# The norms of six tiles of x in the kernel's head go from VectorE to ScalarE

### What is the reference?

```python
def _layernorm(x, axis=-1, eps=1e-05):
    m = jnp.mean(x, axis=axis, keepdims=True)
    v = jnp.var(x, axis=axis, keepdims=True)
    return (x - m) / jnp.sqrt(v + eps)
...
q = _split_heads(jnp.einsum('bnd,df->bnf', x, Wq))
kv = jnp.einsum('bmc,cf->bmf', context, Wkv)
k, v = jnp.split(kv, 2, axis=-1)
# a null key and a null value are put in front of k and v
attn = jax.nn.softmax(jnp.einsum('bhid,bhjd->bhij', q * scale, k), axis=-1)
out = jnp.einsum('bhij,bhjd->bhid', attn, v)
out = jnp.einsum('bnf,fd->bnd', out, Wout)      # then a layer norm
...
x = x + _L0_xattn_ref(_layernorm(x), ctx_2048, ...)   # 16 heads of 64, context 256 x 256 a batch
x = x + _L0_ffn_ref(_layernorm(x), ...)               # 8 experts, top 2, gelu, then a layer norm
```

### What does the change do?

The six normalizations of tiles 2 to 7 leave VectorE. VectorE computes in their place one small tile `shift` = -mean * rstd for the six tiles together, and ScalarE writes `xn` as Identity(rstd * x + shift), one instruction a tile, placed ahead of `wv_part(1)`. TensorE's transposes of those tiles wait for a new semaphore, `xn_act`.

```diff
@@ scalar
             qk_part(0, 4, lead_banks[4])
             qk_part(0, 5, lead_banks[5])
+            act.wait_ge(shift_ok, 1)
+            for t in range(QT, TILES):
+                act.activation(xn[:, t, :], x_sb[:, t, :], ACT.Identity, bias=shift[:, t:t + 1],
+                               scale=rstd[:, t:t + 1]).then_inc(xn_act, 1)
             wv_part(1)
             act.wait_ge(nw_mm, 1)
             act.activation(NW[:, :], Rb[0:HEADS, 0:DIM], ACT.Copy).then_inc(nw_sb, 1)
@@ tensor, x_transposed
                 for t in range(QT * g0, QT * g1):
-                    pe.wait_ge(xn_ok, t + 1)
+                    if t < QT:
+                        pe.wait_ge(xn_ok, t + 1)
+                    else:
+                        pe.wait_ge(xn_act, t - QT + 1)
@@ vector
             qk_part(0, 2, lead_banks[2])
             qk_part(0, 3, lead_banks[3])
-            normalized(range(QT, TILES), 2)
+            rest = slice(QT, TILES)
+            dve.wait_ge(rstd_ok, 2)
+            dve.scalar_tensor_tensor(shift[:, rest], mv[:, rest, 0], -1.0, rstd[:, rest], ALU.mult, ALU.mult).then_inc(shift_ok, 1)
             maxima((0, 1), (0, 0))
             qk_part(0, 4, lead_banks[4])
```

More of the change, by code:

```diff
@@ L127, in build @@
         mhalf = sb("mhalf", [P, TILES])
+        shift = sb("shift", [P, TILES])
         spare = sb("spare", [P, 1])
@@ L173, in build @@
         var_ok, rstd_ok, xn_ok = sem("var_ok"), sem("rstd_ok"), sem("xn_ok")
+        shift_ok, xn_act = sem("shift_ok"), sem("xn_act")
         xnT_mm, xnT_hi, xnT_lo = sem("xnT_mm"), sem("xnT_hi"), sem("xnT_lo")
```

### What did one profiled run look like?

How to read it: one execution, slowest core, us unless ns; L and a number is a source line. 1 busy time by engine, 2 the same in 40 slices (tenths; PEclk the granted TensorE clock), 3 DMA queues, 4 the chain that set the end, 5 groups by cost and what they waited for, 6 DMA issues and landing times.

```text
span 300.2 us, 6007 instructions
## 1 busy us (share of the span) xinstructions
PE 282.9 (94%) x1966; PEld 229.4 (76%) x1966; DVE 228.3 (76%) x578; ACT 217.5 (72%) x574; POOL 118.7 (40%) x215
## 2 busy tenths in 40 slices
PE   6888999999999999999999995899999999999993
PEld 5877877787787778777778763588788887887882
DVE  3898796867467777468774739788999989399986
ACT  3767667878477776678774959669998777867960
POOL 2795695543235424235242468954411014001001
PEclk9999999999999999999999999999999999999998
DMA  7910600000000000000000020243121100221221
GB/s 216 388 70 1 210 4 2 0 2 2 0 0 0 0 0 0 0 0 0 0 0 0 2 72 0 82 129 109 69 59 49 35 37 0 59 81 38 67 76 35
DMA packets 7763, 14.23 MB, mean 47 GB/s; under 512 B 944, under 2 KB 1968, under 8 KB 7744
## 3 DMA queue, kind: packets, MB, share of 16 engines
q1 hardware_dynamic: 7456, 13.67, 13.8%
q10 hardware_dynamic: 288, 0.32, 0.3%
HBM read 13.43 MB, written 0.56 MB: 47 GB/s over the span
## 4 chain that ended last, share of the span: by engine, by line
PE 66%; DVE 15%; ACT 7%; POOL 4%; issue 3%; DMA 3%; SPq 1%; POOLq 0%; DVEq 0%; ACTq 0%
PE Rb L627 19%; PE S L627 10%; PE Ob L680 8%; PE Tb L667 7%; PE Tb L901 7%; PE S L655 7%; DVE QK L976 4%; PE Tb L627 2%; ACT Pr L461 2%; POOL Pr L318 2%; ACT V L593 1%; ACT QK L599 1%; DVE big L976 1%; DVE tmp L1263 1%; DMA V<-in_wq 1%
## 5 line engine op out<-in xcount | busy, mean ns | idle before, releaser
L318 POOL TENSOR_SCALAR Pr<-Pr,rden 128x256 f32<-128x256 f32 x128 | 59.2, 482 | 88.1 <-DVE rden L1076 88.1
L461 ACT ACTIVATE Pr<-S,nm 128x256 f32<-128x256 f32 x128 | 58.8, 480 | 0.0
L593 ACT ACTIVATE V<-S,cols_sb 128x512 f32<-128x512 f32 x64 | 43.4, 691 | 12.8 <-PE S L627 8.2
L627 PE MATMUL S<-xn2T,big 128*128 128x512 f32 x192 | 46.5, 391 | 0.0
L976 DVE TENSOR_TENSOR QK<-V,QK 128x512 fp32r<-128x512 f32 x64 | 41.7, 697 | 4.4 <-ACT QK L599 4.3
L901 PE MATMUL Tb<-QK,big 128*128 128x512 f32 x180 | 43.7, 392 | 0.2 <-DVE QK L976 0.2
L627 PEld LDWEIGHTS S<-xn2T,big 128*128 128x128 f32 x192 | 35.8, 188 | 7.3
L1064 DVE TENSOR_REDUCE mx<-S 128x4 f32<-128x1024 f32 x32 | 39.1, 1223 | 2.2 <-PE S L655 0.8
L901 PEld LDWEIGHTS Tb<-QK,big 128*128 128x128 f32 x180 | 33.5, 188 | 7.6 <-issue 0.6
L599 ACT ACTIVATE QK<-V 128x512 fp32r<-128x512 f32 x64 | 38.8, 636 | 0.0
L667 PE MATMUL Tb<-ident,Pr 128*128 128x128 f32 x256 | 33.6, 274 | 3.5 <-POOL Pr L318 3.5
(11 more groups left out here) (171 smaller groups left out, 417.8 us busy)
## 6 DMA issues: line engine op xcount, KB each, us to landing
Wraw<-in_w_t SPq DMA_DIRECT2D x16, 256.0 KB, 3.0
Pr<-cw_scratch SPq DMA_DIRECT2D x16, 256.0 KB, 3.2
Wraw<-in_wv SPq DMA_DIRECT2D x2, 512.0 KB, 8.1
PT<-in_wk SPq DMA_DIRECT2D x1, 768.0 KB, 6.3
acc<-in_wout SPq DMA_DIRECT2D x1, 512.0 KB, 9.4
V<-in_wq SPq DMA_DIRECT2D x1, 384.0 KB, 5.0
x_sb<-in_x SPq DMA_DIRECT2D x1, 384.0 KB, 6.7
yT<-in_ctx_t SPq DMA_DIRECT2D x1, 384.0 KB, 7.7
```

Of the source, the lines that this page charges most:

```text
L318: last = pool.tensor_scalar(Pr[:, p % 2, h, q, :], Pr[:, p % 2, h, q, :], rden[:, p % 4, h * QT + q:h * QT + q + 1], 1.0, ALU.mult, ALU.mult)
L461: last = act.activation(Pr[:, p % 2, h, q, :], S[:, p % 2, h, q * M:(q + 1) * M], ACT.Exp, bias=nm[:, p % 4, i:i + 1], scale=SCALE, accum_ ...
L593: act.activation(Hf[:, f, :], Hb[f], ACT.Gelu, bias=b1_sb[:, place(u)[0] * FC + f:place(u)[0] * FC + f + 1]).then_inc(gelu_done, 1)
L627: last = pe.matmul(dst, a, b_, start=n == 0, stop=n == len(steps) - 1)
```

### How fast was the old version?

| | |
|---|---|
| median of 3 runs | 302.6 us (302.46 to 302.97) |
| profiled execution | 302.16 us, span 300.2 us |
| granted TensorE clock, mean | 0.997 |
| TensorE (PE) busy | 282.9 us, 94% |
| VectorE (DVE) busy | 228.3 us, 76% |
| ScalarE (ACT) busy | 217.5 us, 72% |
| GpSimd (POOL) busy | 118.7 us, 40% |

### What was predicted before the run?

The prediction took TensorE's first value product to wait on ScalarE's stream through xnT; six norms of 1.5 us, after idle 0.31 and 0.49 us are used up, leave 0.5 us: 302.6 + 0.5 = 303.1 us, range 302.4 to 303.8.

### Did it help?

Run time stayed within half a per cent, up by 0.43%.

The change made the kernel slower by 0.43%: the ratio to the kernel before is 1.0043, with a 95% interval of 1.0025 to 1.0061. The medians are 304.62 us with the change and 303.22 us before, over 20 runs each; the three runs known ahead had a median of 302.6. In microseconds the ratio is 0.0043 x 303.2 = 1.3. The profiled execution took 303.26 us with a span of 301.3 us, against a span of 300.2 before, at the same mean granted clock of 0.997. The trace shows the loss inside a stretch of 8 us.

What follows compares the result with a forecast made beforehand.

Steps and rivals of the forecast that it cites:

- the price of one norm on ScalarE: Six norms ahead of Wv's high half: estimated 0.25 us each for 128 columns, so six cost 1.5 us.
- the forecast's own chain: ScalarE from 23.54: six norms, Wv's half near 25.05 taking 0.95, NW 0.2, exponentials near 26.2 instead of 25.66 us.
- The mechanism: Value product waits for xnT behind ScalarE's exponentials; idle 0.31 and 0.49 us are used up, 0.5 us of delay stays.
- The wait behind NW: TensorE's transposes behind NW wait some 0.4 us, as part of the same 0.5 us delay.
- That the delay would stay: After the value product, TensorE, ScalarE and GpSimd form a closed chain of waits, so 0.5 us stays to the end.
- The way to the other side: Loop's first round: VectorE and GpSimd work 1.4 us earlier loosens waits by about 1 us, 302.0 us; chance of faster 0.08.
- its weakest term: ScalarE's six norms at an estimated 0.25 us each, 1.5 us together, taken from an exponential of 256 columns at 0.35.

### Why was the prediction wrong?

**The main cause.** The change costs 1.3 us because ScalarE needs 2.31 us for six norms at a place where everything it does next is waited for: from the start of Wv's high part its stream runs through NW, the second pair's exponentials and the high parts of QK block 6 and xnT without a gap, and TensorE's first value product waits for VectorE's low parts of these two. With the same six activations put on ScalarE of the kernel before, and VectorE left as it was, the kernel took 1.0040 times its time (1.0014 to 1.0065), against 1.0043 for the change itself. The sum is 2.31 us put in, less the idle time of ScalarE that they fill: from Wv's high part to NW it was 1.35 us from start to start and is 0.94, and from NW to the exponentials it was 0.77 and is 0.16. That is 1.02 us filled, and 1.29 us are left.

**The step that failed: the price of one norm on ScalarE.** The forecast took 0.35 us for an exponential of 256 columns with a bias, took off 128 columns, and came to 0.25 us each, 1.5 us for six. Measured are 0.385 and 2.31 us. So the delay came to 1.3 us instead of 0.5. Most of the 0.8 us between is the second operand: the exponential has a bias from a tile and a constant as scale, the norm has both from tiles. Six activations with neither took 298 ns each, with the bias alone 390 ns, with both 482 ns; 92 ns for the scale is 0.55 us for six. The remaining 0.04 us for each came with the row that was carried over, an exponential that reads PSUM and is followed by a read of its accumulator: the 0.35 us are the step to that read (25.77 to 26.12), and the next exponential starts 0.45 us after the first (26.22). The runs don't take these two apart. The Trainium skill (ScalarE: Activation LUTs, What ACT_TABLE_LOAD costs) gives about 93 ns for each operand read per partition; the runs agree, with 92. The six norms at their measured price, in the forecast's own chain, start the first of the second pair's exponentials (`en`) at 23.59 + 2.31 + 0.94 + 0.16 = 27.00 us, which is where it started.

**The mechanism held but for details, and this size made the miss.** The forecast had the value product held by the low part of xnT, that by ScalarE behind the exponentials, and the idle time around NW used up first, and the trace shows this. Two readings were not exact, and neither moves the sum. VectorE's low part of xnT was not held by ScalarE's high part of xnT, which had ended some 0.15 us before, but came right behind the low part of QK block 6, for whose high part VectorE had waited; ScalarE writes both one after the other. And TensorE stood still not once ahead of the value product, but also for 0.21 us at 24.79 and 0.17 us at 27.85. The forecast expected 0.5 us of delay and got 1.30 at the value product. So 303.1 us came out too low, and the measured median of 304.62 us lies above the range that ended at 303.8. The baseline was part of that: over 20 runs the kernel before had a median of 303.22 us and not 302.6. But 302.6 x 1.0043 = 303.9 us is outside too.

**The wait behind NW was undersized with it.** Expected were 0.4 us of waiting ahead of the transposes of the normalized tiles, and it took 0.97. It is the same delay seen earlier, not a second one: TensorE still idled 0.88 us afterwards.

**That the delay would stay was right, but for another reason.** It was 1.30 us in the first round of the loop, 1.12 at 174 us and 1.1 in the span. The forecast gave a closed chain of waits through TensorE, ScalarE and GpSimd as the reason. In the trace TensorE works through: the 19.97 us from the first value product to the loop's first round are the same in both kernels, with TensorE busy for 19.89 of them before and for 19.97 after.

**The way to the other side did not open.** The forecast allowed for VectorE's and GpSimd's earlier work to loosen the loop's first round by about 1 us. VectorE's maxima did start 1.42 us earlier, but their result waited 2.8 us for ScalarE. With the norms on neither engine the value product started 0.63 us earlier than before, and the loop's first round 0.66 us earlier. So the relief of VectorE is worth 0.63 us at the value product, only if ScalarE is not loaded for it, and the loop adds next to nothing. It is not the 1.4 us that the maxima gain, as ScalarE still waits for TensorE ahead of NW.

**The range was too narrow for its weakest term.** Its sum rested on one number without a row of its own kind, multiplied by six; an error of 0.14 us in it is 0.8 us, more than the 0.7 us on either side of the forecast. The forecast held a change within 0.2% for likeliest, at 0.50, and gave what came, slower by over 0.2%, 0.42.

### What carries over to other kernels?

Before work moves to another engine, ask what that engine does next and who waits for it: VectorE's 1.63 us were worth 0.63 us at the product that waits, and ScalarE's 2.31 us delayed it by 1.26 us against the kernel before, with VectorE relieved and without, and by 1.89 us (1.26 + 0.63) against the kernel with the norms on neither engine. Price an instruction on the new engine from a row with the same kinds of operands: for small tiles the operands read per partition (92 ns each) weigh almost as much as 128 columns (some 0.11 us, an estimate from the changed kernel's two high parts of xnT, 0.57 us for 512 columns and 0.36 for 256). An idle gap of the receiving engine takes up only what can be placed in front of it: 1.39 us of ScalarE's idle time lay ahead of `QK<-Ob` at 23.09, and the norms stood behind it. Their input `shift` is ready at 22.68 us, so by these rows about 0.4 us of it were within reach, as an estimate; no run tried that.

### What did the runs show of the hardware?

TensorE's granted clock fell in two of the profiled executions near the end of attention, and that hides differences of this size in a single span. In the changed kernel with neither bias nor scale from a tile, the rows of TensorE by stretch (duration, busy time and count, granted clock, DMA share, GB/s) are:

```profile
172.00:175.00 3.00, 3.00 (x21) 1.00 0.00 0
175.00:178.00 3.00, 3.00 (x16) 0.69 0.25 91
178.00:181.00 3.00, 3.00 (x26) 0.74 0.35 89
```

The clock was at its upper level (1.00, which is 2.4 GHz) and TensorE busy throughout in the 3 us ahead; the means of 0.69 and 0.74 show parts of the next 6 us at the lower one (1.2 GHz). The kernel before and the changed one were as busy in the same 3 us and kept 1.00. The execution with the drop was 0.13 us ahead of the kernel before at TensorE's first product with NW (173.12 against 173.25) and 1.12 us behind at GpSimd's next power at 231.50 (before: 230.38): 1.25 us were lost between. In the kernel with the norms on neither engine the clock fell elsewhere:

```profile
184.00:187.00 3.00, 1.09 (x8) 1.00 0.00 0
187.00:190.00 3.00, 2.96 (x14) 0.56 0.54 175
```

There TensorE had been busy for 1.09 of the 3 us before. In the profiled executions of the kernel before and of the change it was busy for 1.30 and 1.40 us in the same stretch, and the clock stayed at 1.00. What sets it off in one execution and not in another is open. It is why spans of 301.3 us both for the kernel with neither operand and for the change don't mean that the two heads cost the same; the rows at 30 us do not depend on it.
